# Time mix of a four-stage attention kernel: half projections of k between the narrow matmuls, one down-projection in other banks, first sums of y one slot later

## The chip, the cores and the metric

The kernel runs on one core of one Trainium2 chip. The metric is the device time of one launch in microseconds; three runs are given for the kernel before, and one more execution was recorded by the hardware profiler. Engines are called as the profile calls them: PE (matmuls; PEld are its weight loads), DVE (vector), ACT (activation functions), POOL (a second vector engine), SP (which only issues transfers here).

## What is computed

Four layers run one after the other on 16 batches of 256 tokens of width 512: two cross-attentions, an RWKV block (time mix and channel mix), and a cross-attention with a feed-forward part. Only the time mix is touched. Cut to that:

```python
xa = _ln(x, ln1_w, ln1_b)
sx = concat([state[:, 1:2] - xa[:, :1], xa[:, :-1] - xa[:, 1:]], axis=1)
xxx = tanh((xa + sx * maa_x) @ maa_w1).reshape(b, l, 5, 32)
xxx = einsum('blfd,fde->blfe', xxx, maa_w2)
xm = xa[:, :, None] + sx[:, :, None] * (maa_stack + xxx)
xk, xw, xv, xr, xg = (xm[:, :, j] for j in range(5))
w = exp(-exp(time_decay + tanh(xw @ td_w1) @ td_w2))
r, k, v, g = xr @ Wr.T, xk @ Wk.T, xv @ Wv.T, silu(xg @ Wg.T)
def step(s, rkvw):                       # over the 256 tokens, 32 heads of 16 x 16
    a = k_t[..., :, None] * v_t[..., None, :]
    out = einsum('bhi,bhij->bhj', r_t, u * a + s)
    return a + w_t[..., :, None] * s, out
...                                      # y: group norm over each head, then times g
```

## The kernel before

`time_mix` handles one batch per turn, features on the 128 partitions, four chunks (KC) of 256 tokens (T) on the free axis. The recurrence of a batch is cut into 16 units (UN). A unit passes through the engines in a fixed chain: SP loads 512 KB of v, spread over the partitions, into one of eight buffers (`load_v`, into C_V); DVE multiplies by k (`product_kv`), POOL adds pairs of tokens (`add_pairs`, into C_K), DVE scans (`unit`, into C_S), POOL multiplies by r (`multiply`, back into C_V), and PE sums over the state's rows (`reduce`: four matmuls of 32 columns) into the bank YB. Eight units fill YB; then DVE takes it out (`evict_y`), and the next `reduce` waits for that.

A turn c has 32 half slots on PE, ACT and DVE and 16 slots on POOL and SP. Each engine's program is a loop over the half slots with the work written out by hand under `if s == ...`: the units of batch c-1, the front of batch c (`front`: all projections), and the tail of batch c-2 (`tail`: group norm). So the half-slot number alone sets the order on an engine; semaphores make it wait. Nothing is reordered at run time.

The front of a batch is one long chain. The last steps of a turn are `shift` on DVE, which needs the layer norm of the next batch and its column 0 (`load_column0` into C_xaT, 2 KB, issued by SP behind the loads of v), and writes C_sx and C_xi. In the next turn PE projects C_xi down (w1, the matmuls with w_maa_w: 128 and then 32 columns), ACT takes tanh (C_tx), and `up` projects it up five times with 32 rows (w_maa_w2a and b). Each `up` fills two banks, DVE's `mix` makes C_mix out of them, POOL's `add` completes it, and a large projection follows: v first (w_Wv), then the decay (w_td_w, 64 columns and then 64 rows), k (w_Wk), r (w_Wr) and g (w_Wg). ACT takes v out (C_vT); SP stores it in 16 transfers (`store_v`) and only then goes on with `load_v`, since the units read v back from there.

Banks: kb holds k for the units, FA and FB (two each) serve all other projections in turn; the profile writes FA and kb as vbank and FB and YB as bank. `coefficients`, `with_k` and `with_v` make the terms of a batch that need no recurrence. In `tail`, the mean is 128x128 matmuls (C_yT with C_mean), the variance is 16 matmuls of 8 moving columns (var), and the factors are spread back by 128x128 matmuls with ident (rbc).

## Time and profile before

| | |
|---|---|
| runs | 4422.47, 4426.78 and 4427.94 us, median 4426.78 |
| profiled execution | 4419.5 us, span 4417.8 us |
| time mix, 1187 to 2434 us | 1247 us, about 16 turns |
| PE, DVE, ACT, POOL busy in it | 1112.85, 977.04, 307.26, 1077.09 us |
| granted PE clock in it | 0.86 |

The granted clock is a mean of two levels, 2.4 GHz (written 1.00) and 1.2 GHz (0.50). A matmul's record can be longer than its share of PE, since matmuls overlap. A turn is read here from the end of one C_xi to the end of the next.

### The profile page before, as it was taken

What the parts mean: (1) busy time and instruction counts of PE and PEld (TensorE: products, weight loads), DVE (VectorE), ACT (ScalarE), POOL (GpSimd) and SP (SyncE); (2) the same over time, 40 slices, a digit from 0 to 9 for tenths busy, and PEclk for the clock granted to TensorE, in tenths of its full rate; (3) what the DMA queues carried; (4) which work ended last, traced back from release to release, by engine and by line L of the source; (5) the groups of instructions that cost most, each with busy time, mean ns of one, the idle gap of its engine ahead of it and who ended that gap; (6) DMA issues with size and microseconds to landing.
All of it is one profiled execution on the core that took longest, in us unless ns stands there. A gap on an engine that the chain in (4) does not pass through costs nothing. (4 is left out here: it accounts for less than half of the span.)

```text
span 4417.8 us, 68982 instructions
## 1 busy us (share of the span) xinstructions
PE 3954.5 (90%) x24992; PEld 3199.5 (72%) x24992; DVE 2566.4 (58%) x5804; ACT 1756.8 (40%) x4451; POOL 2517.9 (57%) x2106
## 2 busy tenths in 40 slices
PE   6999996999789998999987699969999987999999
PEld 5777775898566666666664588757777767999998
DVE  5777664343477778777787466556767753121211
ACT  4666664332122222222222333346666653333332
POOL 3776765111388888888888466537777761111110
PEclk9999998999788898888887799979999988999999
DMA  4555443322345444444444222154444423000000
GB/s 130 126 126 125 122 125 91 123 86 68 74 120 138 113 128 133 122 133 120 126 129 124 91 67 68 48 135 121 121 121 121 121 72 103 27 22 20 30 20 20
DMA packets 312930, 431.54 MB, mean 98 GB/s; under 512 B 69808, under 2 KB 217776, under 8 KB 312592
## 3 DMA queue, kind: packets, MB, share of 16 engines
q1 hardware_dynamic: 305680, 401.96, 34.6%
q0 software_dynamic: 6912, 25.17, 1.4%
q8 instruction: 200, 3.28, 0.3%
q14 instruction: 138, 1.13, 0.1%
HBM read 267.64 MB, written 58.72 MB: 74 GB/s over the span
## 5 line engine op out<-in xcount | busy, mean ns | idle before, releaser
L1335 POOL TENSOR_TENSOR C_V<-C_S,C_rT 128x1024 f32<-128x1024 f32 x256 | 552.1, 2157 | 129.3 <-DVE C_S L1271 128.8
L697 POOL TENSOR_SCALAR A_s<-A_s,A_rsum 128x256 f32<-128x256 f32 x512 | 473.7, 942 | 206.2 <-DVE A_rsum L670 204.2
L697 POOL TENSOR_SCALAR E_s<-E_s,E_rsum 128x256 f32<-128x256 f32 x512 | 473.3, 942 | 188.5 <-DVE E_rsum L670 188.5
L2009 DVE TENSOR_TENSOR F_hp_lo<-F_h,F_hp_hi 128x512 fp32r<-128x512 f32 x128 | 89.6, 700 | 465.3 <-ACT F_hp_hi L1974 465.2
L1271 DVE TENSOR_TENSOR_SCAN C_S<-bank,C_K 128x512 f32<-128x512 f32 x256 | 310.6, 1213 | 45.5 <-POOL C_K L1345 35.2
L491 ACT ACTIVATE E_s<-E_s,E_smin 128x256 f32<-128x256 f32 x512 | 256.1, 502 | 194.5 <-DVE E_smin L584 190.1
L491 ACT ACTIVATE A_s<-A_s,A_smin 128x256 f32<-128x256 f32 x512 | 256.0, 502 | 194.4 <-DVE A_smin L584 188.1
L1260 DVE TENSOR_TENSOR C_V<-C_V,vbank 128x1024 f32<-128x1024 f32 x256 | 307.7, 1202 | 13.9 <-DMA C_V<-act_vT 13.9
L1345 POOL TENSOR_TENSOR C_K<-C_V 128x508 f32<-128x508 f32 x256 | 276.0, 1078 | 54.5 <-DVE C_V L1260 54.4
L997 PE MATMUL bank<-C_V,C_gather 128*32 128x256 f32 x2048 | 188.4, 433 | 74.4 <-DVE C_yT L1279 50.6
L584 DVE CUSTOM_DVE_ANT_0 E_s<-vbank,E_mb 128x256 f32<-128x256 f32 x512 | 194.4, 416 | 53.9 <-PE vbank L374 53.7
L584 DVE CUSTOM_DVE_ANT_0 A_s<-vbank,A_mb 128x256 f32<-128x256 f32 x512 | 194.5, 416 | 43.8 <-PE vbank L374 42.4
L2042 POOL TENSOR_TENSOR F_aTp_lo<-F_aT,F_aTp_hi 128x1024 fp32r<-128x1024 f32 x16 | 38.4, 2398 | 314.9 <-ACT F_aTp_hi L1992 314.9
L117 PE MATMUL bank<-w_pj_hi,F_hp_lo 128*128 128x512 f32 x512 | 202.2, 395 | 0.0
L117 PE MATMUL bank<-w_pj_hi,F_hp_hi 128*128 128x512 f32 x512 | 202.2, 395 | 0.0
L117 PE MATMUL bank<-w_pj_lo,F_hp_hi 128*128 128x512 f32 x512 | 201.8, 394 | 0.0
L385 PE MATMUL bank<-ident,E_s 128*128 128x128 f32 x1024 | 162.9, 283 | 38.5 <-POOL E_s L697 26.4
L385 PE MATMUL bank<-ident,A_s 128*128 128x128 f32 x1024 | 160.3, 280 | 35.4 <-POOL A_s L697 26.8
L1328 POOL TENSOR_TENSOR C_mix<-C_mix,C_xaT 128x1024 f32<-128x1024 f32 x80 | 174.4, 2180 | 24.1 <-DVE C_mix L1187 24.1
L385 PEld LDWEIGHTS bank<-ident,E_s 128*128 128x128 f32 x1024 | 116.8, 143 | 87.4 <-POOL E_s L697 49.8
L385 PEld LDWEIGHTS bank<-ident,A_s 128*128 128x128 f32 x1024 | 116.6, 141 | 84.0 <-POOL A_s L697 56.5
L997 PEld LDWEIGHTS bank<-C_V,C_gather 128*32 128x32 f32 x2048 | 46.5, 113 | 159.7 <-issue 121.9
(402 smaller groups left out, 12407.3 us busy)
## 6 DMA issues: line engine op xcount, KB each, us to landing
C_V<-act_vT SPq DMA_DIRECT2D x256, 512.0 KB
A_Qs<-A_QKp_hi SPq DMA_DIRECT2D x128, 128.0 KB, 2.5
A_Ks<-A_QKp_hi SPq DMA_DIRECT2D x128, 128.0 KB, 2.5
E_Ks<-E_QKp_hi SPq DMA_DIRECT2D x128, 128.0 KB, 2.5
E_Qs<-E_QKp_hi SPq DMA_DIRECT2D x128, 128.0 KB, 2.5
A_raw<-in_ctx SPq DMA_DIRECT2D x16, 512.0 KB, 4.1
A_whole<-in_xT SPq DMA_DIRECT2D x16, 512.0 KB, 5.2
A_Qs<-A_QKp_lo SPq DMA_DIRECT2D x64, 128.0 KB, 2.6
```

The lines of the kernel that those rows point to most:

```text
L117: ins = PE.matmul(out, lhs[x], rhs[y], start=first and i == 0 and j == 0, stop=last and i == n - 1 and j == 2)
L385: ins = PE.transpose(tb[:, kt * T + t * P:kt * T + (t + 1) * P], sm[h % NS][:, t, kt * P:(kt + 1) * P], ident[:, :])
L491: ins = ACTE.activation(sm[h % NS][:, t, :], sm[h % NS][:, t, :], ACT.Exp, scale=-1.0, bias=smin_t[:, t, h:h + 1], accum_out=ssum[:, t, h: ...
L584: DVE.tensor_tensor_reduce(out=sm[h % NS][:, t, :], in0=sb[h % 2][:, t * T:(t + 1) * T], in1=mb[b % 2][:, :], scale=1.0, scalar=FMAX, op0= ...
L697: POOL.tensor_scalar(sm[h % NS][:, t, :], sm[h % NS][:, t, :], rsum_t[:, t, h:h + 1], None, ALU.mult).then_inc(*normed.inc())
L997: ins = PE.matmul(YB[32 * j:32 * (j + 1), G % 2 * T:(G % 2 + 1) * T], gather[:, q, :], Vk[N % NV][:, j, :], start=q == 0, stop=q == QN - 1)
L1260: DVE.tensor_tensor(Vk[N % NV][:, :, :], Vk[N % NV][:, :, :], kb[g // 2][:, None, g % 2 * T:(g % 2 + 1) * T].broadcast_to([P, JQ, T]), ALU ...
L1271: DVE.tensor_tensor_scan(Sx[N % NX][:, :, :].rearrange("p j t -> p (j t)"), WB[:, :], Kp[N % NX][:, :, :].rearrange("p j t -> p (j t)"), 0 ...
L1328: POOL.tensor_tensor(mf[i % 3][:, :, :], mf[i % 3][:, :, :], xaT[:, :, 1:T + 1], ALU.add).then_inc(*added.inc())
L1335: POOL.tensor_tensor(Vk[N % NV][:, :, :].rearrange("p j (t e) -> p j t e", e=2), Sx[N % NX][:, :, :, None].broadcast_to([P, JQ, TP, 2]), r ...
L1345: POOL.tensor_tensor(Kp[N % NX][:, :, 1:TP], v[:, :, 0:T - 2:2], v[:, :, 1:T - 2:2], ALU.add).then_inc(*paired.inc())
L2009: DVE.tensor_tensor(hp[n % NH][1][:, :, :], hf[n % 2][:, :, :], hp[n % NH][0][:, :, :].bitcast(F32), ALU.subtract).then_inc(*lo_h.inc())
```

## The change

Work is moved between half slots; nothing that is computed changes. `plain_T` is cut into two `half_T`. The first half of k's projection (kb[0]) runs in two pieces around var; of the second (kb[1]) one piece stays at the end of the turn, and the other moves into the next turn, behind the first `up`. `with_k` of that second half moves from half slot 1 to 5 on DVE, and `decay_r` from slot 1 to 4 on POOL. w1 writes FB in place of FA, the first `up` FA and the second FB, and the waits follow. The two matmul groups of the decay move to half slots 9 and 12, v's second half to 10, var to 14, the fourth and fifth `up` to 16 and 18, rbc to 19; ACT, DVE and POOL follow by one or two. The first `reduce` after each change of YB is issued together with the second.

```diff
+                    def half_T(bank, w, xT, c2, c):
+                        m = 2 * c2 + c
+                        for k in range(KC):
+                            ins = PE.matmul(bank[:, c * T:(c + 1) * T], w[:, k, m * P:(m + 1) * P], xT[:, k, :],
+                                            start=k == 0, stop=k == KC - 1)
+                        return ins
...
                             PE.wait_ge(*xi(b + 1))
                             for c, rows_ in ((0, P), (1, DM)):
-                                if b:
-                                    PE.wait_ge(*(pv(2 * b - 1) if c else cv(2 * b - 1)))
+                                PE.wait_ge(*xa_made(2 * b + c + 1))
                                 for q in range(KC):
-                                    ins = PE.matmul(FA[c][0:rows_, 0:T], w1[:, q, c * P:c * P + rows_], xi_t[:, q, :],
+                                    ins = PE.matmul(FB[c][0:rows_, 0:T], w1[:, q, c * P:c * P + rows_], xi_t[:, q, :],
...
-                            up(b, 0, FB, xa_made(2 * b + 1), xa_made(2 * b + 2))
+                            up(b, 0, FA, *([cv(2 * b - 1), pv(2 * b - 1)] if b else [xa_made(1), xa_made(2)]))
...
-                        elif s == 16:
+                        elif s == 13:
                             PE.wait_ge(*added(NMIX * b + 3))
                             if b:
                                 PE.wait_ge(*kv(UN * (b - 1) + UN // 2))
-                            plain_T(kb[0], wk, mf[2], 0).then_inc(*mmp.inc())
-                        elif s == 19:
+                            half_T(kb[0], wk, mf[2], 0, 0)
+                        elif s == 15:
+                            half_T(kb[0], wk, mf[2], 0, 1).then_inc(*mmp.inc())
...
-                            plain_T(kb[1], wk, mf[2], 1).then_inc(*mmp.inc())
+                            half_T(kb[1], wk, mf[2], 1, 0)
...
                             done = units(c, s // 2, 2)
-                            if done is not None and s % 2:
+                            if done is not None and s % 2 and done % (2 * QN):
+                                if done % (2 * QN) == 1:
+                                    reduce(done - 1)
                                 reduce(done)
                             if c >= 2:
                                 tail(c - 2, s)
+                            if 1 <= c <= B and s == 3:
+                                half_T(kb[1], wk, mf[2], 1, 1).then_inc(*mmp.inc())
...
-                            if 1 <= c <= B and s == 1:
+                            if 1 <= c <= B and s == 5:
                                 with_k(c - 1, 1)
```

PE at the end of one turn and the start of the next, from k's second half to the third `up`; before:

```order
L885 MATMUL vbank<-C_mix,w_Wk 128x256 x8
L997 MATMUL bank<-C_V,C_gather 32x256 x4
L936 MATMUL vbank<-C_xi,w_maa_w 128x256 x4
L936 MATMUL vbank<-C_xi,w_maa_w 32x256 x4
L997 MATMUL bank<-C_V,C_gather 32x256 x4
L897 MATMUL bank<-C_tx,w_maa_w2a 128x256 x4
L997 MATMUL bank<-C_V,C_gather 32x256 x4
L897 MATMUL vbank<-C_tx,w_maa_w2a 128x256 x4
L997 MATMUL bank<-C_V,C_gather 32x256 x4
L1013 MATMUL bank<-C_yT,C_mean 128x256 x4
L897 MATMUL vbank<-C_tx,w_maa_w2a 128x256 x4
```

and now (C_gather is a `reduce`; the size is that of the output):

```order
L884 MATMUL vbank<-C_mix,w_Wk 128x256 x4
L1001 MATMUL bank<-C_V,C_gather 32x256 x4
L938 MATMUL bank<-C_xi,w_maa_w 128x256 x4
L938 MATMUL bank<-C_xi,w_maa_w 32x256 x4
L1001 MATMUL bank<-C_V,C_gather 32x256 x4
L900 MATMUL vbank<-C_tx,w_maa_w2a 128x256 x4
L1001 MATMUL bank<-C_V,C_gather 32x256 x4
L884 MATMUL vbank<-C_mix,w_Wk 128x256 x4
L900 MATMUL bank<-C_tx,w_maa_w2a 128x256 x4
L1017 MATMUL bank<-C_yT,C_mean 128x256 x4
L900 MATMUL vbank<-C_tx,w_maa_w2a 128x256 x4
L1001 MATMUL bank<-C_V,C_gather 32x256 x8
```

Half of k's projection has moved over w1 to between the first two `up`, and the `reduce` ahead of the mean is now behind the third `up`.

PE in the middle of the turn, from v's first half to the fourth `up`; before:

```order
L885 MATMUL vbank<-C_mix,w_Wv 128x256 x8
L997 MATMUL bank<-C_V,C_gather 32x256 x4
L885 MATMUL vbank<-C_mix,w_Wv 128x256 x8
L997 MATMUL bank<-C_V,C_gather 32x256 x4
L955 MATMUL bank<-C_mix,w_td_w 64x256 x4
L1025 MATMUL vbank<-C_mean,C_sq 128x8 x8
L997 MATMUL bank<-C_V,C_gather 32x256 x4
L964 MATMUL bank<-C_tdt,w_td_w 128x256 x4
L997 MATMUL bank<-C_V,C_gather 32x256 x4
L897 MATMUL vbank<-C_tx,w_maa_w2a 128x256 x4
L885 MATMUL vbank<-C_mix,w_Wk 128x256 x8
```

and now:

```order
L884 MATMUL vbank<-C_mix,w_Wv 128x256 x8
L1001 MATMUL bank<-C_V,C_gather 32x256 x4
L957 MATMUL bank<-C_mix,w_td_w 64x256 x4
L884 MATMUL vbank<-C_mix,w_Wv 128x256 x8
L1001 MATMUL bank<-C_V,C_gather 32x256 x4
L966 MATMUL bank<-C_tdt,w_td_w 128x256 x4
L1001 MATMUL bank<-C_V,C_gather 32x256 x4
L884 MATMUL vbank<-C_mix,w_Wk 128x256 x4
L1029 MATMUL vbank<-C_mean,C_sq 128x8 x8
L1001 MATMUL bank<-C_V,C_gather 32x256 x4
L884 MATMUL vbank<-C_mix,w_Wk 128x256 x4
L900 MATMUL vbank<-C_tx,w_maa_w2a 128x256 x4
```

The decay's first projection now stands ahead of v's second half, and var between the two halves of k.

## Rows read from the trace of the kernel before

**Rows 1.** Busy time by stretch: start:end, length, engines, granted clock, DMA share, GB/s

```profile
1187.00:2434.00 1247.00, 1112.85 (x5930) 769.60 (x5929) 977.04 (x1317) 307.26 (x718) 1077.09 (x708) 0.86 0.47 125
1738.60:1815.60 77.00, 68.52 (x388) 48.48 (x388) 61.92 (x88) 20.35 (x47) 67.79 (x45) 0.93 0.50 131
```

**Rows 2.** Timeline of DVE around `shift`: start, us, what, [idle before <-releaser]

```profile
1656.49 2.32 DVE L1613 SCALAR_TENSOR_TENSOR C_xi<-C_sx,c_L_xattn_maa_x,C_xaT 128x256 f32<-128x256 f32 x4
...
1735.67 1.23 DVE L1194 TENSOR_TENSOR C_sx<-C_xaT 128x1024 f32<-128x1024 f32 x1 [2.30 <-DMA C_xaT<-in_ctxT]
1736.93 1.67 DVE L1613 SCALAR_TENSOR_TENSOR C_xi<-C_sx,c_L_xattn_maa_x,C_xaT 128x256 f32<-128x256 f32 x4
...
1812.67 1.23 DVE L1194 TENSOR_TENSOR C_sx<-C_xaT 128x1024 f32<-128x1024 f32 x1 [2.05 <-DMA C_xaT<-in_ctxT]
```

**Rows 3.** Timelines of ACT (v's second half) and of SP's issues, over two turns

```profile
1689.24 0.60 ACT L1100 ACTIVATE C_vT<-vbank 128x512 f32<-128x512 f32 x1 [3.52 <-PE vbank L885]
...
1689.86 8.15 SPq L846 DMA_DIRECT2D act_vT<-C_vT  x16
1698.06 23.03 SPq L855 DMA_DIRECT2D C_V<-act_vT  x8
...
1769.01 7.29 SPq L846 DMA_DIRECT2D act_vT<-C_vT  x16
```

**Rows 4.** DMA packets of 1698 to 1736, and of 1466 to 1480

```profile
DMA packets 2047, 4.79 MB, mean 126 GB/s; under 512 B 632, under 2 KB 952, under 8 KB 2046
...
DMA packets 693, 2.68 MB, mean 191 GB/s; under 512 B 40, under 2 KB 40, under 8 KB 692
```

**Rows 5.** Column 0 in 14 turns: DVE's waits (us, times), time to landing; one at 1168

```profile
  DMA C_xaT<-in_ctxT: 8.7, 7
...
DMA to landing us min/median/max: 6.0/11.6/13.8
...
DMA to landing us min/median/max: 2.0/2.0/2.0
```

**Rows 6.** Timeline of DVE: `shift` in the turn that ends at 1498.5

```profile
1493.85 2.27 DVE L1194 TENSOR_TENSOR C_sx<-C_xaT 128x1024 f32<-128x1024 f32 x1
```

**Rows 7.** Timeline of PE over one turn and the start of the next

```profile
1672.68 1.08 PE L997 MATMUL bank<-C_V,C_gather 128*32 128x256 f32 x8 [2.99 <-DVE C_yT L1279]
1673.69 3.77 PE L1013 MATMUL bank<-C_yT,C_mean 128*128 128x256 f32 x8
1677.39 1.99 PE L897 MATMUL vbank<-C_tx,w_maa_w2a 32*128 32x256 f32 x8
1679.31 0.64 PE L997 MATMUL bank<-C_V,C_gather 128*32 128x256 f32 x8
...
1689.62 1.94 PE L955 MATMUL bank<-C_mix,w_td_w 128*64 128x256 f32 x8
...
1698.25 3.78 PE L897 MATMUL vbank<-C_tx,w_maa_w2a 32*128 32x256 f32 x8
1701.96 5.02 PE L885 MATMUL vbank<-C_mix,w_Wk 128*128 128x256 f32 x16
...
1733.43 3.72 PE L885 MATMUL vbank<-C_mix,w_Wk 128*128 128x256 f32 x16
1740.47 3.59 PE L936 MATMUL vbank<-C_xi,w_maa_w 128*128 128x256 f32 x15 [2.75 <-DVE C_cvT L1222]
```

**Rows 8.** Timeline of DVE: the second half of the mean's subtraction, and the third `mix`

```profile
1677.50 0.69 DVE L1285 TENSOR_TENSOR C_yT<-C_yT,bank 128x512 f32<-128x512 f32 x1 [0.56 <-PE bank L1013]
...
1679.24 1.64 DVE L1187 SCALAR_TENSOR_TENSOR C_mix<-vbank,c_L_xattn_maa_stack,C_sx 128x256 f32<-128x256 f32 x4
```

**Rows 9.** Busy time of a stretch at the lower clock (columns as in rows 1)

```profile
1694.50:1704.60 10.10, 10.10 (x29) 6.52 (x28) 6.26 (x11) 7.54 (x13) 6.49 (x6) 0.50 0.39 92
```

**Rows 10.** Timeline of PE: w1 at 1817, and a first `reduce` at 1789

```profile
1817.46 5.18 PE L936 MATMUL vbank<-C_xi,w_maa_w 128*128 128x256 f32 x15 [2.50 <-DVE C_cvT L1222]
...
1789.15 0.64 PE L997 MATMUL bank<-C_V,C_gather 128*32 128x256 f32 x8 [2.88 <-DVE C_yT L1279]
```

More of the change, by code:

```diff
@@ L879, in pe_program @@
                     PE.wait_ge(*consts(3 + QN + 2))
-                    def plain_T(bank, w, xT, c2):
-                        for c in range(2):
-                            m = 2 * c2 + c
-                            for k in range(KC):
-                                ins = PE.matmul(bank[:, c * T:(c + 1) * T], w[:, k, m * P:(m + 1) * P], xT[:, k, :],
-                                                start=k == 0, stop=k == KC - 1)
-                        return ins
+                    def half_T(bank, w, xT, c2, c):
[4 more added lines that the diff above has]
+                        return ins
+                    def plain_T(bank, w, xT, c2):
+                        half_T(bank, w, xT, c2, 0)
+                        return half_T(bank, w, xT, c2, 1)
                     def up(b, i, to, *freed):
@@ L940, in front @@
                             PE.wait_ge(*tx(b + 1))
-                            up(b, 0, FB, xa_made(2 * b + 1), xa_made(2 * b + 2))
+                            up(b, 0, FA, *([cv(2 * b - 1), pv(2 * b - 1)] if b else [xa_made(1), xa_made(2)]))
                         elif s == 3:
-                            up(b, 1, FA, tx(b + 1), tx(b + 1))
+                            up(b, 1, FB, tx(b + 1), tx(b + 1))
                         elif s == 6:
-                            up(b, 2, FA, mixed(10 * b + 3), mixed(10 * b + 4))
-                        elif s in (8, 9):
-                            c2 = s - 8
+                            up(b, 2, FA, mixed(10 * b + 1), mixed(10 * b + 2))
+                        elif s in (8, 10):
+                            c2 = (s - 8) // 2
                             PE.wait_ge(*added(NMIX * b + 1))
@@ L950, in front @@
                             plain_T(FA[c2], wv, mf[0], c2).then_inc(*mmp.inc())
-                        elif s == 11:
+                        elif s == 9:
                             PE.wait_ge(*added(NMIX * b + 2))
-                            PE.wait_ge(*(cv(2 * b) if b else mixed(10 * b + 1)))
+                            PE.wait_ge(*(cv(2 * b) if b else mixed(10 * b + 3)))
                             for q in range(KC):
@@ L956, in front @@
                             ins.then_inc(*tdmm.inc())
-                        elif s == 13:
+                        elif s == 12:
                             PE.wait_ge(*tdt(b + 1))
@@ L1014, in tail @@
                                 ins.then_inc(*meaned.inc())
-                        elif s == 12:
+                        elif s == 14:
                             PE.wait_ge(*sq(b + 1))
@@ L1027, in tail @@
                                 ins.then_inc(*var.inc())
-                        elif s == 18:
+                        elif s == 19:
                             PE.wait_ge(*spreadr(b + 1))
@@ L1090, in front @@
                                 ACTE.wait_ge(*w2mm(10 * b))
-                            ACTE.activation(tx_t[:, 0, :], FA[0][:, 0:T], ACT.Tanh)
-                            ACTE.activation(tx_t[0:DM, 1, :], FA[1][0:DM, 0:T], ACT.Tanh).then_inc(*tx.inc())
-                        elif s in (9, 10):
-                            c2 = s - 9
+                            ACTE.activation(tx_t[:, 0, :], FB[0][:, 0:T], ACT.Tanh)
+                            ACTE.activation(tx_t[0:DM, 1, :], FB[1][0:DM, 0:T], ACT.Tanh).then_inc(*tx.inc())
+                        elif s in (9, 11):
+                            c2 = (s - 9) // 2
                             if b:
@@ L1177, in mix @@
                     def mix(b, i):
-                        f, bank = ORDER[i], FB if i == 0 else FA
+                        f, bank = ORDER[i], FB if i == 1 else FA
                         if i >= 3:
@@ L1366, in pool_program @@
                                 add_pairs(ahead)
-                            if 1 <= c <= B and s == 1:
+                            if 1 <= c <= B and s == 4:
                                 decay_r(c - 1, 1)
@@ L1379, in pool_program @@
                                 norm_rstd(nst, c + 1, agg, nrm, rstd)
-                            if c >= 2 and s == 12:
+                            if c >= 2 and s == 11:
                                 POOL.wait_ge(*zev(c - 1))
```

31 lines of the change are left out of this document (16 added, 15 removed).

## Prediction

> **What bounds the kernel now.** I read the busy time by stretch first. The change touches the time mix alone, 1247 of 4417.8 us [rows 1]. There PE is busy 89% of the time, POOL 86%, and the mean clock is 0.86, so no engine is full and none can be called the bound. I therefore followed one turn from the end of C_xi to the end of the next. These ends lie at 1656.49 + 2.32 = 1658.81, at 1736.93 + 1.67 = 1738.60, and 1.67 us after the last `shift` (12.67 + 1.23 + 1.67, at 1815.6) [rows 2]: turns of 79.8 and 77.0 us.
>
> The first of them has four links, and each starts when the one before it ends. (1) From C_xi to v's second half out of its bank: 1689.24 + 0.60 - 1658.81 = 31.0 us. (2) SP issues the 16 stores of v: 8.2 us, in which it issues no load. (3) Then it issues eight loads of v and column 0 behind them, which lands when DVE's wait ends, at 1735.67: 37.6 us after 1698.06 [rows 2, 3]. (4) `shift`: 1.23 + 1.67 us and a gap, 2.9. Sum 31.0 + 8.2 + 37.6 + 2.9 = 79.7. The next turn reads 30.4 + 7.3 + 36.4 + 2.9 = 77.0.
>
> Link 3 is bytes: eight loads are 4.2 MB, which at the 126 GB/s of that stretch take 33 us [rows 4]. Column 0 is 2 KB and lands in 2.0 us where nothing is ahead of it, here in 11.6 (median of 14) to 13.8 us [rows 5]. So it stands behind the loads, and no engine's order shortens that.
>
> But the engines are hardly slower. DVE waited for column 0 in only 7 of 14 turns, 8.7 us in all [rows 5]. In the turn that ends at 1498.5 the loads ran at 191 GB/s [rows 4], column 0 took the least time of all, 6.0 us [rows 5], and DVE came to `shift` at 1493.85 with no wait [rows 6]; there the chain over DVE, POOL and PE set the turn. Turn by turn I count nine of thirteen full turns that the stream holds (the waits, and two where column 0 lands within 1.5 us of its use) and four where it lands 3 to 6 us early.
>
> **The change part by part.**
>
> *w1 in FB.* w1 begins at 1740.47, though C_xi was ready at 1738.60; the wait was for DVE's `with_v` to free FA [rows 2, 7]. FB is free long before. Gain 1.9 us at the head of each turn. The first `up` now has the wait for FA; w1 itself takes 3.6 us, in which `with_v` ends, so that costs nothing.
>
> *Half of Wk behind the first `up`, the first `reduce` later.* PE stood 2.99 us for DVE's `evict_y` ahead of a `reduce` [rows 7]. That `reduce` is moved, but the mean behind it waits for the same eviction, and now for the second `mix` in FB too. Half of Wk (3.72 / 2 = 1.9 us) fills most of the hole. The second first `reduce` of a turn stood 2.88 us [rows 10]; it is now behind Wr, and that wait goes. Both also delay one load of v by a slot; two or three loads are queued ahead of the second, so the stream does not run dry.
>
> *with_k from slot 1 to 5.* DVE's 1.7 us move behind `evict_y`. They are still ahead of the third `mix`, whose end frees the banks for Wv. That `mix` ends at 1679.24 + 1.64 = 1680.9, 22.1 us after C_xi, with only 0.56 us of idle shown shortly before it [rows 8]; all that work stays ahead of it. So Wv's first half can start when half of that `mix` is done, at 22.1 - 0.6 - 0.8 = 20.7 us, however fast PE becomes.
>
> *The decay's first projection between the halves of v.* From there link 1 is Wv 3.7, `reduce` 0.6, decay 1.9, Wv 3.7, ACT 0.6 [rows 3, 7]: 20.7 + 10.5 = 31.2, against 31.0 now. What PE wins ahead of Wv (the hole, and a mean at half clock, 3.77 where full clock would take about half) it returns: DVE is not earlier, and the 1.9 us of the decay now lie on the path.
>
 In the turn with clock 0.93 [rows 1] DVE was ready for `shift` at 1812.67 - 2.05 = 1810.6, 72.0 us after C_xi; in the slower turn at 1735.67 - 2.30, 74.6 us [rows 2]. That is 2.6 us for that turn's better clock, on the engines' chain.
>
> A rule of the Trainium skill speaks against this part. In "TensorE: Matmul & The Clock Gate", What's actually happening, the clock is set by how busy PE has been, and activity releases it. By that rule these ten microseconds should have run at full clock, since PE was busy 10.10 of 10.10 us; the row differs, and I go by the row. By the rule the whole part would give nothing.
>
> *What comes instead.* Where the stream holds the turn, an earlier chain only waits longer, and PE idles ahead of w1. It idled 2.50 us there at 1817, and w1 then took 5.18 us where it took 3.59 the turn before [rows 7, 10]. With the chain 2.6 + 1.9 us earlier and half a Wk moved away, PE idles some 5 us or more there, and I expect w1 at the lower clock in most such turns. The 1.6 us hide under DVE, which reaches the second `mix` about 12 us after C_xi. They stop hiding if the lower clock lasts through both `up`s and the half of Wk between: w1 7.2, tanh and handing over 0.9, `up` 3.8, `reduce` 1.1, Wk 3.7, `up` 3.8 is 20.5 us, and the second `mix`, which can start on the first half of that, slips by about 5. So the cost is between 0 and 5 us in such a turn, by the share of turns where it lasts; I take 1.5, nearer to the one row, where it did not last.
>
> **The sum.** In nine turns the stream decides: link 1 unchanged, 1.0 us gained at `shift` (2.9 us where POOL stands, as in the 77 us turn; C_sx alone takes 2.27 instead of 1.23 where it does not [rows 2, 6]), 1.5 lost at w1: 9 x 0.5 = +4.5. In four turns the engines decide: 2.6 + 1.9 = 4.5 gained, 4 x 4.5 = -18. POOL's 67.8 us of work in a turn [rows 1] leave room for that. The turns at the end have no column 0 and lose a wait like the 2.88: -3. Sum -16.5. The profiled execution took 4419.5 us, so 4403; the median of the timed runs lies 7.3 us higher, so 4410.
>
> **The rivals.**
>
> *The engines decide everywhere.* Half of the transfers of column 0 were not waited for, and the loads can run at 191 GB/s. If the new order lets them, all thirteen turns gain 4.5: -58.5 - 3 = -61.5, 4365. Against it: the slow rate is the usual one, and it needs no engine.
>
> *Slower: a cold w1 that lasts.* If the lower clock holds from w1 to the second `up` in the turns that the stream holds, link 1 grows by 5, less the 1.0 at `shift`: 9 x 4 = +36, -18 and -3 as above: +15, 4442. It decides as soon as the second `up` is later than DVE's arrival at the second `mix`, 12 us after C_xi. For it: the idle time grows by the change's own success. Against it: the one such w1 in the rows was over in 5.18 us.
>
> *The clock does not rise.* If idle time and not narrow work lowers it (the skill's rule above), the middle part stays at 0.50. The engines' turns then gain 1.9 alone: 4 x 1.9 = 8, the others lose little: 4420.
>
> **Chances.** Forecast (4380 to 4432) 0.46, engines everywhere 0.22, cold w1 0.20, clock unchanged 0.12. About 0.2% is what a measurement of this kernel can tell from no change: 4418 and 4436 are the bounds. Of the forecast's 0.46 I put 0.30 below and 0.16 between; with 0.22 of the second, 0.03 and 0.07 of the last, and 0.02 of the cold w1 within, faster is 0.55, same 0.25, slower 0.20. The range holds the forecast, most of the first rival and of the cold w1: 4360 to 4446.
>
> **What the profile would show.** w1 within 0.2 us of C_xi's end; the wait of the first `reduce`s gone from the list of waits, one of about 1 us ahead of the mean in its place; the mid-turn stretches at 0.50 gone or halved, and the clock over 0.88 in the time mix. If I am right on the stream, v's second half still leaves its bank about 31 us after C_xi, DVE's wait for column 0 grows from 8.7 us to 30 or more, POOL stands longer at the turn's end, and the turns come to 77 to 80 us where the loads run at 126 GB/s. Wrong would be: turns of 75 us with column 0 landing late, link 1 under 29 us or over 34, or loads that run faster throughout.

## The result: 0.8% slower

The changed kernel takes 4453.95 us (median of 8 runs, 4446.16 to 4469.39), the kernel before 4421.44 us (8 runs, 4411.40 to 4429.77): a ratio of 1.0082, 95% interval 1.0067 to 1.0098. Forecast were 4410 us, and a range that ended at 4446.

The profiled execution of the changed kernel has a span of 4452.5 us, 34.7 more than that of before. Of this, 4.8 us lie ahead of the first C_xi, where the program is the same, 1.0 in the first two turns, and 28.8 in the thirteen turns between the third and the last C_xi: 82.10 us for a turn instead of 79.88. The busy time of the time mix (columns as in [rows 1]):

```profile
1187.00:2434.00 1247.00, 1066.34 (x5830) 750.88 (x5834) 956.88 (x1298) 299.33 (x700) 1041.15 (x686) 0.91 0.46 121
...
1692.50:1706.10 13.60, 12.79 (x40) 8.47 (x41) 11.49 (x21) 1.79 (x3) 13.60 (x10) 0.50 0.35 119
```

The clock rose from 0.86 to 0.91, as intended. POOL is less busy, as the turns are longer and more of the last ones lies behind 2434 us, where the window ends. The second row is a stretch at the lower clock that the kernel before had there in only one of its thirteen turns. The waits of PE and of DVE in the time mix (us in all, times, longest):

```profile
PE bank L884 <- DVE C_zT L1308: 84.9, 14, 7.4
PE bank L938 <- DVE C_xi L1621: 33.2, 15, 3.4
PE bank L1017 <- DVE C_mix L1195: 18.9, 14, 1.7
...
DVE C_V L1268 <- DMA C_V<-act_vT: 41.9, 29, 4.4
DVE C_sx L1202 <- DMA C_xaT<-in_ctxT: 16.2, 11, 3.0
```

The same view of before had, among others:

```profile
PE bank L997 <- DVE C_yT L1279: 50.6, 19, 7.2
PE vbank L936 <- DVE C_cvT L1222: 30.4, 14, 2.7
...
DVE C_V L1260 <- DMA C_V<-act_vT: 13.9, 10, 3.5
```

The wait of PE for `evict_y` is gone from the list, and so is w1's for `with_v`. In their place PE stands 84.9 us ahead of Wr, for the tail's C_zT. DVE waits 41.9 us for loads of v, three times as long as before.

**A turn, read again.** One turn with long link 1 (C_xi ends at 1677.22 + 2.33 = 1679.55). PE from the mean to v:

```profile
1693.31 3.75 PE L1017 MATMUL bank<-C_yT,C_mean 128*128 128x256 f32 x8 [1.66 <-DVE C_mix L1195]
1696.99 3.78 PE L900 MATMUL vbank<-C_tx,w_maa_w2a 32*128 32x256 f32 x8
1700.70 1.94 PE L1001 MATMUL bank<-C_V,C_gather 128*32 128x256 f32 x16
1702.57 2.08 PE L921 MATMUL bank<-C_ruk,C_byhead 128*128 128x256 f32 x4
1704.44 1.06 PE L928 MATMUL bank<-C_rk,C_byhead 128*128 128x256 f32 x2
1705.29 4.06 PE L884 MATMUL vbank<-C_mix,w_Wv 128*128 128x256 f32 x16
```

In [rows 7] the mean was slow too (3.77), but the `up` behind it took 1.99, the `reduce` 0.64. Here the lower clock lasts through the `up` (3.78), both `reduce`s (1.94) and the coefficients (3.1). v's first half starts 25.7 us after C_xi, its second half is out at 1715.56 + 0.60, 36.6 us after C_xi. Then ACT, SP, and DVE and PE in the same turn:

```profile
1715.56 0.60 ACT L1108 ACTIVATE C_vT<-vbank 128x512 f32<-128x512 f32 x1 [3.35 <-PE vbank L884]
...
1716.18 7.56 SPq L846 DMA_DIRECT2D act_vT<-C_vT  x16
1723.79 24.03 SPq L855 DMA_DIRECT2D C_V<-act_vT  x8
...
1730.58 1.22 DVE L1268 TENSOR_TENSOR C_V<-C_V,vbank 128x1024 f32<-128x1024 f32 x1 [1.73 <-DMA C_V<-act_vT]
...
1736.52 1.27 DVE L1308 TENSOR_TENSOR C_zT<-C_yT,bank 128x512 f32<-128x512 f32 x2
...
1737.34 8.61 PE L884 MATMUL bank<-C_mix,w_Wr 128*128 128x256 f32 x32 [5.78 <-DVE C_zT L1308]
```

DVE's product at 1730.58 is unit 10's. Its load is the first that SP issues behind the stores. DVE waits for it, C_zT stands behind it in DVE's program (with the product of unit 11 and `evict_y` between), and PE stands 5.78 us for C_zT; Wr then takes 8.61 us. In the kernel before, the turn of [rows 2, 3] has that product at 46.6 us after C_xi, where DVE was just free, and C_zT was ahead of the next product:

```profile
1705.39 1.19 DVE L1260 TENSOR_TENSOR C_V<-C_V,vbank 128x1024 f32<-128x1024 f32 x1
...
1708.75 1.51 DVE L1300 TENSOR_TENSOR C_zT<-C_yT,bank 128x512 f32<-128x512 f32 x2 [1.04 <-PE bank L1041]
```

So a turn splits at this product: what comes up to it, and what follows. The table gives means over the thirteen turns of each profiled execution, worked out from the timelines of DVE and ACT as above (us after C_xi's end; "long" is the number of turns with v out after 34 us; "waits" the number in which DVE waits for unit 10's load). The experiments behind it are told below. Each median is of 4 to 12 runs of that kernel. The ratio is against runs of the kernel before on the same chip, whose medians lie between 4412 and 4421 us, so kernels are better compared by their ratios.

| kernel | median us | ratio (95% interval) | v out | long | product 10 | waits | from there | turn |
|---|---|---|---|---|---|---|---|---|
| before | 4421 | 1 | 31.4 | 1 | 46.7 | 2 | 33.2 | 79.9 |
| changed | 4454 | 1.0082 (1.0067 to 1.0098) | 33.9 | 6 | 48.8 | 13 | 33.3 | 82.1 |
| e1 | 4421 | 1.0008 (0.9997 to 1.0019) | 32.3 | 0 | 47.0 | 13 | 33.1 | 80.0 |
| e8 | 4429 | 1.0033 (1.0015 to 1.0052) | 32.4 | 6 | 47.6 | 3 | 33.3 | 80.9 |
| e7 | 4426 | 1.0027 (1.0012 to 1.0042) | 32.6 | 0 | 47.2 | 13 | 33.6 | 80.8 |
| e2 | 4411 | 0.9987 (0.9976 to 0.9998) | 30.9 | 2 | 47.0 | 2 | 32.1 | 79.1 |
| e5 | 4389 | 0.9946 (0.9927 to 0.9965) | 30.4 | 0 | 46.3 | 2 | 31.8 | 78.1 |
| e3 | 4387 | 0.9930 (0.9913 to 0.9947) | 34.0 | 6 | 46.6 | 0 | 32.1 | 78.7 |
| e4 | 4406 | 0.9979 (0.9966 to 0.9992) | 31.4 | 1 | 46.6 | 0 | 33.3 | 79.9 |
| e6 | 4363 | 0.9887 (0.9862 to 0.9912) | 30.5 | 0 | 45.7 | 0 | 30.5 | 76.1 |
| e10 | 4404 | 0.9978 (0.9968 to 0.9988) | 31.2 | 0 | 46.3 | 0 | 33.1 | 79.4 |
| e13 | 4351 | 0.9864 (0.9846 to 0.9881) | 32.1 | 0 | 44.7 | 0 | 30.8 | 75.5 |
| e11 | 4456 | 1.0094 (1.0071 to 1.0116) | 35.1 | 10 | 49.7 | 13 | 33.0 | 82.7 |
| e14 | 4480 | 1.0151 (1.0134 to 1.0167) | 35.7 | 11 | 51.1 | 13 | 33.0 | 84.1 |
| e15 | 4413 | 1.0000 (0.9987 to 1.0013) | 31.1 | 0 | 46.6 | 5 | 32.8 | 79.4 |
| e16 | 4346 | 0.9856 (0.9838 to 0.9873) | 32.4 | 0 | 44.9 | 0 | 30.3 | 75.3 |
| e17 | 4375 | 0.9905 (0.9890 to 0.9920) | 34.3 | 8 | 46.9 | 0 | 30.6 | 77.6 |
| e18 | 4353 | 0.9860 (0.9844 to 0.9876) | 32.4 | 0 | 45.0 | 0 | 30.3 | 75.4 |
| e19 | 4352 | 0.9855 (0.9840 to 0.9870) | 32.4 | 0 | 44.9 | 0 | 30.7 | 75.6 |

A mean over thirteen turns mixes long and short ones. Apart, they read (product 10 and turn, in us; in brackets the number of turns):

| kernel | long turns | short turns |
|---|---|---|
| before | 49.6, 82.9 (1) | 46.5, 79.6 (12) |
| changed | 51.0, 84.0 (6) | 46.9, 80.4 (7) |
| e11 | 50.5, 83.6 (10) | 46.9, 79.7 (3) |
| e14 | 51.7, 84.8 (11) | 47.8, 80.5 (2) |
| e17 | 48.3, 79.0 (8) | 44.8, 75.3 (5) |

So of the 28.8 us that the changed kernel loses in these turns, some 18 are five more long turns at 3.6 us each, and the rest is 0.8 us more in a short turn and 1.2 in a long one.

### The profile page after: what moved, and what is told of

Same layout as the page of the kernel before. It is cut to its first block and busy times, and to the rows that moved or that the text cites. A ratio compares the mean times of both kernels' runs of the same rounds, so it can differ in the third digit from the quotient of the medians.

```text
span 4452.5 us, 68983 instructions
## 1 busy us (share of the span) xinstructions
PE 3920.4 (88%) x24992; PEld 3184.7 (72%) x24992; DVE 2567.1 (58%) x5804; ACT 1758.6 (39%) x4451; POOL 2517.0 (57%) x2106
## 5 line engine op out<-in xcount | busy, mean ns | idle before, releaser
L884 PE MATMUL bank<-C_mix,w_Wr 128*128 128x256 f32 x512 | 150.1, 465 | 93.2 <-DVE C_zT L1308 84.9
L584 DVE CUSTOM_DVE_ANT_0 A_s<-vbank,A_mb 128x256 f32<-128x256 f32 x512 | 194.6, 417 | 44.7 <-PE vbank L374 43.3
L884 PEld LDWEIGHTS bank<-C_mix,w_Wr 128*128 128x128 f32 x512 | 121.5, 241 | 119.3 <-issue 87.1
L1001 PE MATMUL bank<-C_V,C_gather 128*32 128x256 f32 x2048 | 174.3, 418 | 29.9 <-POOL C_V L1343 27.6
L385 PE MATMUL bank<-ident,A_s 128*128 128x128 f32 x1024 | 161.3, 281 | 37.4 <-POOL A_s L697 25.7
```

The costliest lines, as they stand in the source:

```text
L385: ins = PE.transpose(tb[:, kt * T + t * P:kt * T + (t + 1) * P], sm[h % NS][:, t, kt * P:(kt + 1) * P], ident[:, :])
L584: DVE.tensor_tensor_reduce(out=sm[h % NS][:, t, :], in0=sb[h % 2][:, t * T:(t + 1) * T], in1=mb[b % 2][:, :], scale=1.0, scalar=FMAX, op0= ...
L884: ins = PE.matmul(bank[:, c * T:(c + 1) * T], w[:, k, m * P:(m + 1) * P], xT[:, k, :], start=k == 0, stop=k == KC - 1)
L1001: ins = PE.matmul(YB[32 * j:32 * (j + 1), G % 2 * T:(G % 2 + 1) * T], gather[:, q, :], Vk[N % NV][:, j, :], start=q == 0, stop=q == QN - 1)
```

## The experiments

### Why v is late: the lower clock from the mean to Wv

**e1.** The changed kernel, each `reduce` in its own slot again:

```diff
-                            if done is not None and s % 2 and done % (2 * QN):
-                                if done % (2 * QN) == 1:
-                                    reduce(done - 1)
+                            if done is not None and s % 2:
                                 reduce(done)
```

> The changed kernel with one part undone: every reduce is issued in its own slot again, also the first after a change of YB. In the changed kernel link 1 (end of C_xi to v's second half out of its bank) is 32.0 to 32.4 us in some turns and 35.3 to 36.6 in seven, and in those seven PE runs at the lower clock from the mean to Wv. Theory N: what stands between the mean and Wv there is an up of 32 rows and two reduces of 32 columns, and this run of narrow matmuls keeps the clock low; with one of the two reduces back ahead of the mean the clock rises in most of them: at most two turns over 34 us, about 5 x 4.3 = 21 us less than the changed kernel, some 4432. Rival I: PE's idle time ahead of w1, the first up and the mean (2.0 + 1.4 + 1.7 us) brings the clock down, and that stays: as many turns over 35 us as now, time within 5 us of the changed kernel. Rival S: the second delayed reduce of a turn, behind Wr, holds back a load of v and column 0; then column 0 lands earlier after the last store than the 34 to 37 us of now, in all turns.

Measured: no turn over 32.7 us, 33 us less than the changed kernel. Rival I falls: PE still stands 33.2 us for C_xi in all, and the lower clock does not come back. Rival S falls too: column 0 lands 35 to 37 us after the last store in most turns, as before. DVE still waits for unit 10's load in every turn; that part stays.

**e8.** The kernel before, with the same lines the other way round.

> The kernel before with one part of the change alone: the first reduce after each change of YB is issued with the second. Theory N: as in the changed kernel an up and two reduces then follow the mean, the lower clock lasts up to Wv in some of the turns, link 1 is over 34 us in 4 to 8 turns of 14 (one in the kernel before), and the time grows by 4 x 3 to 8 x 4 us, 4430 to 4450. Rival: the part does this only together with the others (with half of Wk moved ahead of w1's end, PE's idle time falls elsewhere), and alone it changes the time by under 8 us, since the wait of 3 us ahead of the reduce becomes a wait ahead of the mean.

Measured: six turns over 34 us instead of one, and slower by 0.15 to 0.52%. So this part alone does it, in either kernel.

**e7.** The changed kernel in its own order; the third `up` reads 128 rows (k comes out as another sum):

```diff
                         w2, r = (w2a if f < 4 else w2b), slice(DM * (f % 4), DM * (f % 4) + DM)
+                        if i == 2:
+                            r = slice(0, P)
```

> The changed kernel in its own order, but the third up of a turn reads all 128 rows of its weights and of C_tx where the kernel reads 32 (k then comes out as another sum; the number and length of the matmuls stay). It stands between the mean and the two reduces ahead of Wv. Theory N, few rows keep the clock low: mean and up together are then 16 matmuls of 128 rows and columns in a row, the clock rises by their end, no or at most two turns have link 1 over 34 us, and the time falls by about 6 x 4.3 = 20 to 28 us to 4426 to 4434, although nothing is earlier or later in the program. Rival I, idle time alone: the same PE idles as long as in the changed kernel, seven turns stay over 35 us and the time at 4450 to 4458.

Measured: no turn over 33.3 us, 28 us less (24 by the ratios). PE after a mean that is as slow as in the changed kernel, and behind the same idle time:

```profile
1514.77 3.75 PE L1019 MATMUL bank<-C_yT,C_mean 128*128 128x256 f32 x8 [1.66 <-DVE C_mix L1197]
1518.31 3.09 PE L902 MATMUL vbank<-C_tx,w_maa_w2a 128*128 128x256 f32 x8
1521.33 1.07 PE L1003 MATMUL bank<-C_V,C_gather 128*32 128x256 f32 x16
1522.34 1.13 PE L923 MATMUL bank<-C_ruk,C_byhead 128*128 128x256 f32 x4
```

The `up` still begins at the lower clock (3.09 us), but the clock is up again at its end: the `reduce`s take 1.07 us, where they took 1.94. Nothing was moved. The Trainium skill says in "TensorE: Matmul & The Clock Gate", What's actually happening, that the clock follows how busy PE has been. In these runs that does not tell the two apart: PE is busy from the mean to Wv in both, only the rows of this `up` differ, and the clock rose in one of them.

### What the decay between v's halves costs

**e2** puts the decay's first projection behind v's second half again (the second one behind the next piece of Wk); **e5** is e1 and e2 together.

```diff
-                        elif s in (8, 10):
-                            c2 = (s - 8) // 2
+                        elif s in (8, 9):
+                            c2 = s - 8
...
-                        elif s == 9:
+                        elif s == 11:
                             PE.wait_ge(*added(NMIX * b + 2))
```

> The changed kernel with the decay's first projection (1.94 us) behind v's second half again, its second projection behind the next piece of Wk. Theory, stream: a turn is link 1, the stores of v, eight loads and the shift, so every turn is shorter by that 1.9 us: link 1 30.1 us in the turns with 32.0 now, 34.6 in the turns with 36.5, and 15 x 1.9 = 28 us less in all, about 4425. Rival, engines: DVE waits for column 0 by 0.5 to 2.3 us in most turns of the changed kernel and not at all in the others, so the engines are next within about 1 us and the gain stops there: about 10 us less, 4444.

> The changed kernel with two parts undone together: the first reduces in their own slots and the decay's first projection behind v's second half. The runs with one of them undone gave 4420.5 and 4410.5 us against 4454 for the changed kernel. Theory: the first removes the long stretch at the lower clock (link 1 of 35 to 36.6 us in seven turns there, at most 32.7 without), the second takes 1.9 us off link 1 in every turn, and the two add up as far as the stream holds the turn: link 1 30.2 to 30.8 in every turn, none over 33, turns of 77.5 to 78.5 us, 4395 to 4402. Rival: the two edits undo the same loss (the second alone left only two long turns), and then this run is no faster than the better of the two, 4410.

Measured: v out at 30.2 us in most turns, 1.8 us earlier, as expected. But e2 gained 43 us and not 28: long turns fell from six to two as well (why is open), DVE waits at unit 10 in two turns instead of thirteen, and what follows takes 32.1 us instead of 33.3. In e5 the two add up: 4389.

### What behind v holds the turn

**e3 and e4**: the first eight stores go out when v's first half is out, in the changed kernel and in that of before.

```diff
-                        SP.wait_ge(*v_made(2 * f + 2))
                         for g in range(KC):
+                            if g % 2 == 0:
+                                SP.wait_ge(*v_made(2 * f + g // 2 + 1))
```

> The changed kernel, and SP issues the first eight stores of v when v's first half is out, only the other eight behind the second half. Between the halves ACT leaves 6 us, so eight stores (about 4 us) are issued in it. Theory, stream: link 2 (the stores behind the second half) falls from 7.3 to 8.9 us to about 4, the loads of v and column 0 come 3.5 to 4 us earlier in every turn, and the turn follows: 15 x 3.5 to 4 = 52 to 60 us less, about 4397. Rival, engines: ACT's layer norm of the next batch ends only 1 to 3 us ahead of column 0 in the changed kernel; if it doesn't move with the loads, the turn gains 1 to 2 us at most, 15 to 30 us in all, 4424 to 4439.

> The kernel before with the same edit alone: the first eight stores of v when v's first half is out. The halves are 4.2 us apart there, so that eight stores just fit. Theory, stream: link 2 falls from 7.3 to 8.2 us to about 4; the nine turns that the stream holds gain up to 3.7 us until the engines hold them, the four others little: 20 to 40 us less than the kernel before, 4380 to 4400. If the changed order does shorten the engines' chain, the changed kernel with this edit ends below this one; if not, this one stays ahead by the difference in link 1. Rival, engines: column 0 lands earlier, DVE doesn't start earlier: within 8 us of the kernel before.

Measured: the changed kernel gains 66 us and passes the other by 19, with its long turns still there. That is near the first theory's 52 to 60, but not by its column 0, as e11 and e17 show below: what went is DVE's wait for the load of unit 10. The kernel before gains 10 us, which neither of its two forecasts had (20 to 40, and under 8), and its turns stay at 79.9 although column 0 lands 2.3 us earlier on average (71.8 instead of 74.1 us after C_xi). What it gains lies outside of these turns: in the profile 4 us ahead of them, 7 between the last C_xi and the last store of z, and 7 behind that, where the program is the same. That was the first sign against the prediction's stream: before, the engines held the turn. DVE's waits in e4:

```profile
DVE C_V L1261 <- DMA C_V<-act_vT: 2.6, 2, 1.8
DVE C_sx L1195 <- DMA C_xaT<-in_ctxT: 1.8, 1, 1.8
```

**e6** is e5, **e13** is e1, each with the stores by halves.

> The same, and the first eight stores of v are issued when v's first half is out. On the kernel before, this edit took 3.7 us off link 2 but the turns stayed at 79.1 to 80.8 us, column 0 landing 3 to 6 us early: there the engines held the turn right behind the stream. On the changed kernel it brought the short turns to 75.5 to 77.3 us. Theory: what is left of the change (w1 in the other banks, half projections of k, var, the later ups) has shortened the engines' chain by some 3 us, which only shows where the stream is out of the way: turns of 75.5 to 77, all of them, 4355 to 4375, below both kernels. Rival: the engines' chain is no shorter, the edit gains about 10 us as on the kernel before: 4385 to 4395.

> The changed kernel with the first reduces in their own slots and the stores by halves; the decay's first projection stays between the halves of v. With that projection moved back as well it was 4362.8 us. Theory: where the engines hold the turn at 75 us, link 1 of 32 instead of 30.2 us still delays the loads by 1.8 us and the slack of column 0 there was 1 to 4 us, so part of it shows: turns of 75.5 to 77 us, 4365 to 4390. Rival: link 1 is on the path all the same, 15 x 1.8 = 27 us more, 4390 or over.

Measured: 76.1 and 75.5 us for a turn; e13's 4351 us lie 14 below its forecast. Where unit 10's load is in time, the decay between v's halves costs nothing that shows: e13 keeps it there and is no slower. **e9** is e6 with column 0 issued ahead of its slot's load (expected: within 6 us of e6; measured 4366.7 us, ratio 0.9894, 0.9877 to 0.9910): column 0 landed 4.4 us earlier, and the time stayed within the noise.

**e10**: the kernel before with the stores by halves, and w1 in FB (the first `up` FA, the second FB).

> The kernel before with the stores by halves (4406 us, turns of 79.1 to 80.8 us held by the engines) and one part of the change alone: w1 writes FB, the first up FA, the second FB, with the waits that follow. Theory: the 1.9 us wait of w1 for DVE's with_v lies on the engines' chain, and where the stream is out of the way the turn gets it back in full: 77.6 to 79 us, 14 x 1.9 = 27 us less, 4379. Rival: DVE, which has with_k and its units ahead of the first mix, doesn't start the second mix any earlier, and the gain is lost there: turns of 79 us and more, 4398 to 4406; the other 4 us by which the changed order's chain is shorter then come from the moved work in the middle of the turn.

Measured: 0.5 us for a turn in the profile, not 1.9, and by the ratios nothing (0.9978 against 0.9979 in e4); the rival had it. So most of the 4 us by which the engines are quicker in the changed order come from its other moves.

**e11**: the changed kernel, column 0 issued one slot earlier.

```diff
+                            if c + 1 < B and s == 11:
+                                previous(c + 1)
                             ahead = units(c, s, -AHEAD)
                             if ahead is not None:
                                 load_v(ahead)
-                            if c + 1 < B and s == 12:
-                                previous(c + 1)
```

> The changed kernel, and SP issues column 0 ahead of the load of v that waits for the delayed reduce behind Wr, a slot earlier. POOL's last add, which it waits for, ends 57 to 62 us after C_xi, the load comes at 63 to 68, so column 0 is issued at 57 to 62 with two loads fewer ahead of it and lands some 8 us earlier. Theory: it is no longer waited for (0.5 to 3 us in eleven turns, 16.6 us in all), but the units of the same turn wait for the same stream of loads (PE stands 4.3 us ahead of Wr, behind DVE's product that waits for a load), so the rest stays: 10 to 18 us less, 4436 to 4444. Rival: column 0 alone holds the turn; the engines' gain of 4 us then shows in the short turns: 40 us less, 4414.

Measured: column 0 lands 68 to 74 us after C_xi, 5.6 us or more ahead of its use, and is waited for nowhere; the time does not change. Ten of its turns are long instead of six, though, which hides something: turns of the same kind are 0.4 (long) and 0.7 us (short) shorter. So column 0 holds that much at most, less than either forecast. Two waits remain as they were:

```profile
PE bank L884 <- DVE C_zT L1308: 84.7, 14, 6.9
...
DVE C_V L1268 <- DMA C_V<-act_vT: 37.4, 29, 3.7
```

**e14, e15, e16**: v is stored twice in a row, so that a load reads 16 groups of rows where it read 8 (the changed kernel, the kernel before, and e13).

```diff
-                                     src[:, None, :].broadcast_to([GH, RS, JQ * T])).then_inc(*ld_v[N % NV].inc())
+                                     src[:, None, :].broadcast_to([2 * GH, RS // 2, JQ * T])).then_inc(*ld_v[N % NV].inc())
```

> The changed kernel, and the stores write every row group of v twice in a row, so that a load of v reads 16 groups where it read 8 (each group then goes to 8 partitions and not to 16; the 512 KB of a load stay). In the trace of the kernel before, 8.2 packets of 4 KB are under way at a time on average while loads run, at 126 as at 191 GB/s. Theory, rate: link 3 is what eight loads take on half of the DMA engines; with 16 groups some 16 packets are under way, the loads run at 180 GB/s or more, column 0 and the units' loads come 10 us earlier, and the turns come down to what the run with the stores by halves gave or below it, 4370 to 4390; the turns with a long stretch at the lower clock stay. Rival, place: it is column 0's place in the queue or SP's order of issue that matters, not the rate, or the rate is set by memory: then the stores, now of twice the bytes, only add, 4450 to 4475.

> The kernel before with the same edit of stores and loads. Theory: there the engines hold the turn at 79.9 us whatever the stream does, as with the stores by halves (4406): 4395 to 4410, although the loads run at 180 GB/s or more. Rival: the loads hold the kernel before as well, and the run with the stores by halves only moved the stores: 4360 to 4385.

> The changed kernel with the first reduces in their own slots and the stores by halves (4351 us, column 0 waited for by 26.6 us in eleven turns, turns of 75.5 us on average and 74.7 without a wait), and v written twice. Theory, rate: no wait for column 0 is left, but the shift then runs beside POOL and takes 1.7 us longer, so turns of 74.7 us all through: 13 x 0.8 = 10 us less, 4336 to 4345. Rival, place or memory: the doubled stores add, 4351 to 4370.

The edit did to the loads what it was to do, if not in full: over the 30 us behind the stores DMA moved 161 to 180 GB/s in e14, and 120 to 135 in the changed kernel. DMA packets of e14 in a stretch of loads, 1569 to 1578 us (compare 126 and 191 in [rows 4]), and DVE at unit 10's product:

```profile
DMA packets 576, 2.11 MB, mean 234 GB/s; under 512 B 63, under 2 KB 63, under 8 KB 575
...
1569.06 1.22 DVE L1270 TENSOR_TENSOR C_V<-C_V,vbank 128x1024 f32<-128x1024 f32 x1 [2.58 <-DMA C_V<-act_vT]
```

Yet the changed kernel became slower by 26 us. The stores of twice the bytes ended 10.8 us after v, not 8.0, and the quicker load gave back 2.3. So turns of the same kind are only 0.1 (short) and 0.7 us (long) longer than in the changed kernel; the rest is that eleven are long instead of six, for which the edit shows no reason. The rate of the loads did not hold the turn either. What is left is when the first of them is issued. The kernel before did not notice (1.0000). In e16, 4346 us, between its two forecasts, no turn waits for the stream, and twelve of thirteen come to 74.9 to 75.2 us: this is the engines' own chain.

**e17, e18, e19** test this directly. SP issues the loads of units 10 and 11 ahead of the stores (the changed kernel; e1; e13):

```diff
-                            if c < B and s == 5:
+                            if c < B and s == 7:
                                 store_v(c)
```

> The changed kernel, and SP issues the loads of units 10 and 11 ahead of the stores of v (in its slots 5 and 6, the stores move to slot 7), all transfers as they were. In the changed kernel DVE waits at the product of unit 10 in 13 of 13 full turns, 2.2 us each, 6.9 us after the last store; in the kernel before in 2 of 13. With the loads at twice the rate that wait was 2.7 us, and the turns no shorter. Theory, load of unit 10: SP stands at the stores until v is out, and the load behind them is late; issued ahead of them it is there in time, v's own lateness no longer matters up to that product, which comes 46.6 us after C_xi as with the stores by halves, and the turns come to 78.7 us, 4380 to 4392, though the last store and all later loads come no earlier. Rival: the later loads and column 0, which still come behind the stores, hold the turn: 4445 to 4460.

> The same with the first reduces in their own slots (4420.5 us with that alone, 4351 with the stores by halves as well). Theory, load of unit 10: the wait of 2.0 us there goes, PE doesn't stand ahead of Wr, turns of 75.5 to 77 us, 4350 to 4372; column 0 still comes 37 us after the stores and may hold some turns at 77 to 78. Rival, later loads: 4410 to 4420.

> Both: loads of units 10 and 11 ahead of the stores, the first eight stores when v's first half is out, first reduces in their own slots. Theory: nothing waits for the load of unit 10 in either (4351 us with the stores by halves alone), so within 8 us of 4351; with fewer loads behind the stores column 0 is waited for less, so rather below it. Rival: the first eight stores now come behind two loads and v's store is later: over 4360.

One number changed, and the changed kernel went from 4454 to 4375 us, 1% under the kernel before and 5 us below what was expected. SP's issues, DVE's waits and PE's Wr in e17:

```profile
1674.48 6.66 SPq L855 DMA_DIRECT2D C_V<-act_vT  x2
1681.20 7.60 SPq L846 DMA_DIRECT2D act_vT<-C_vT  x16
1688.84 19.78 SPq L855 DMA_DIRECT2D C_V<-act_vT  x6
...
DVE C_V L1268 <- DMA C_V<-act_vT: 1.8, 3, 0.8
DVE C_sx L1202 <- DMA C_xaT<-in_ctxT: 0.4, 2, 0.2
...
1699.61 7.14 PE L884 MATMUL bank<-C_mix,w_Wr 128*128 128x256 f32 x32 [3.54 <-DVE C_zT L1308]
```

v is as late as ever (34.3 us on average, eight long turns), and its stores end at 42.8 us, later than in the changed kernel. But the two loads are out before, the product comes at 46.9 us, PE stands 3.54 us ahead of Wr and not 5.78, and Wr is back at 7.14 us.

The expectation that v's lateness would then no longer matter failed. The product at 46.9 us is a mean of 48.3 in the long turns and 44.8 in the short ones, and long turns still take 3.8 us more, with no wait for the load. The lower clock delays the engines themselves: the fourth `mix` on DVE, ahead of this product, stands 0.72 us for PE's fourth `up` in every turn, and begins 41.6 to 41.9 us after C_xi in the short turns, 44.9 to 46.2 in the long ones. So it is in the turn above, a long one (44.9):

```profile
1690.27 1.67 DVE L1195 SCALAR_TENSOR_TENSOR C_mix<-vbank,c_L_xattn_maa_stack,C_sx 128x256 f32<-128x256 f32 x4 [0.72 <-PE vbank L900]
...
1693.27 1.19 DVE L1268 TENSOR_TENSOR C_V<-C_V,vbank 128x1024 f32<-128x1024 f32 x1
```

Nearly all that e18 gains on e17 in the thirteen turns are these eight long ones.

e13's stores end 36.0 us after C_xi and e18's 40.9, and their turns take 75.5 and 75.4 us: with the load of unit 10 in time, the end of the stores makes no difference. e19 adds nothing to this. The load of unit 11 is only issued when v is nearly out, so e19's first eight stores go out no earlier than in e18 (the last at 40.8). e13, e16, e18 and e19 beat both kernels, by 1.4% against the kernel before.

## Why the prediction was wrong

**The step that failed is the chain of a turn.** "Link 3 is bytes", with column 0 behind eight loads, was read from a wait that was there and from a sum that fitted. But DVE's 8.7 us for column 0 in seven turns were hardly a loss: where it waited 2.3 us, `shift` took 2.9 us from there, and where it did not wait, 4.6, with C_sx 2.27 us beside POOL and not 1.23 [rows 2, 6]. e4 and e15 took nearly all of the wait away, and the turns of the kernel before stayed within 0.5 us. So the count of nine turns held by the stream (in the thirteen full turns six with a wait and three with column 0 just ahead) and four by the engines was wrong: the engines held practically all. In the changed kernel the wait for column 0 grew to 16.2 us, not to the 30 that the prediction named as its sign.

**The true link of SP to the engines was missed.** The loads behind v's stores are not all needed at the turn's end. The first is unit 10's, needed 46.7 us after C_xi, and it came just in time. No row showed a wait there, since in the kernel before there was next to none (2 of 13 turns). With the 6.4 to 7.5 us that this load takes from issue to DVE's start in the changed kernel, the slack before was an estimated 0 to 1.5 us. On average 2.5 us more in link 1 became 2.1 us more at this product, and the turn grew by 2.2. In the short turns DVE is free for it at 44.7 to 45.1 us, sooner than before (46.5 in most turns), and stands 1.5 to 2.9 us for the load. In the long turns DVE comes late itself, at 48.0 to 49.3, and waits on top. e17, e18 and e13 take this wait away and bring the short turns to some 75 us.

**Link 1 was said to stay at 31.2 us; it was 33.9.** In the short turns it is 32.1. The 10.5 us from Wv's start on came out, but Wv starts 21.5 to 22.0 us after C_xi and not at 20.7: the third `mix` begins at 20.5 us, as before (20.4). DVE's idle 0.56 us ahead of it is gone, but now DVE stands 0.67 us for POOL's `add_pairs` ahead of the first `mix`. In five of seven short turns PE waits for that third `mix`, or for POOL's `add`, as here (C_xi ends at 1598.09):

```profile
1619.62 3.69 PE L884 MATMUL vbank<-C_mix,w_Wv 128*128 128x256 f32 x16 [0.97 <-DVE C_mix L1195]
```

In six turns the lower clock adds 3 to 4.6 us. By e1, e8 and e7 this comes from the delayed first `reduce`. The prediction priced that move at nothing: it saw a wait of 2.99 us go, and not that an `up` of 32 rows and two `reduce`s of 32 columns then stand in a row behind a mean at the lower clock.

**The rival on the other side had the sign, not the place.** It put the lower clock at w1. There it is harmless, as the prediction's own row said: in the turn that follows the long one read above (C_xi ends at 1763.65), w1 took 5.26 us and v was out at 32.0.

```profile
1763.70 5.26 PE L938 MATMUL bank<-C_xi,w_maa_w 128*128 128x256 f32 x15 [2.66 <-DVE C_xi L1621]
```

Its "link 1 grows by 5" was close to what long turns show, its 4442 us near the result by luck, since the mechanism is another; its chance of 0.20 was too low. It also took off 18 us for turns that the engines decide, and none gained.

**What comes next behind a wait that goes.** The tail's C_zT moved by one slot on DVE, from behind the product of unit 10 to behind that of unit 11 and `evict_y`. The prediction named the wait of the second first `reduce` as gone (2.88 us) and looked no further: PE stood 6.0 us a turn ahead of Wr instead, and Wr took 9.4 us on average where it took 7.3, at the lower clock.

**What was right.** The part on the middle of the turn and the engines' gain of 4.5 us: e16 and e18 have turns of 75.3 and 75.4 us, against 79.9 and 79.4 in e4 and e15, 4.0 to 4.6 us less. Time at the lower clock fell from 19.7 us a turn to 4.5 and 5.8. w1's own share was mis-sized, 0.5 us at most instead of 1.9 (e10), so the middle of the turn gave some 3.5 to 4 and not 2.6; that the total came out is in part luck. The gain was real and, in the changed kernel, out of reach behind one load and the long turns: in e17, which has all of the change, the short turns take 75.3 us and the long ones 79.0.

**Open.** What decides which turns are long is not settled: 6, 6, 8, 10 and 11 are long in the profiles of the changed kernel, e3, e17, e11 and e14, with the same order on PE. The runs of the changed kernel spread from 4446 to 4469 us.

## What to carry to other kernels

A queue that stands at a wait holds everything behind it: for each transfer list who needs it first, and how much time is left there, also where no wait is shown today; and before calling a wait the bound, take it away in an experiment and see if the turn moves. When a narrow matmul is moved, look at what it then stands beside: here, what stood in one row behind a slow stretch decided how long that stretch lasted.

## What the hardware did that was not expected

- The same eight matmuls of an `up`, with 128 rows instead of 32, ended a stretch at 1.2 GHz in which PE was busy either way: 1.07 us for the `reduce`s behind them instead of 1.94.
- A load whose source has 8 groups of rows runs on half of the DMA engines: about 8 packets were under way at a time, at 126 and at 191 GB/s in the two stretches of [rows 4]; with 16 groups there were about 16, at 234 GB/s (e14). "DMA: Bandwidth & Descriptors" of the Trainium skill, in the section on why a DMA increments its semaphore by 16, says that the slowest dimension's size sets the number of engines, the largest up to 16 that divides it; the trace agrees. The higher rate was worth some 5 us at most here (e16 against e13, whose ranges overlap).
- Stores of 64 KB in place of 32 KB took 10.8 us from v to the last issue, in place of 8.0, at the same count of 16.
